# Output projection as three fp32r products, put between the next query and key projections; next input transposed between the last two banks of probabilities

**Profile.** One profiled execution on the slowest core, in us unless ns is written; L12 is line 12 of the kernel. 1 busy time (PEld: TensorE's weight loads), 2 busy tenths in 40 slices (PEclk: granted clock), 3 DMA queues, 4 the chain that ended last, 5 costly groups with the idle time before them and its releaser, 6 DMA issues.

```text
span 1445.3 us, 32369 instructions
## 1 busy us (share of the span) xinstructions
PE 1364.8 (94%) x11669; PEld 1238.4 (86%) x11733; DVE 1134.5 (78%) x2732; ACT 1016.0 (70%) x3245; POOL 357.8 (25%) x684
## 2 busy tenths in 40 slices
PE   7999999999989998899999999999999999999984
PEld 6888888888879997789988989888898898888973
DVE  5787778776768776678888888888888888888764
ACT  5788777778865555667677777777777777777743
POOL 2212222222226664103122121221212212221111
PEclk9999999999999999999999999999999999999997
DMA  7500000000000000000000000000000000000000
GB/s 248 175 2 2 2 2 2 2 2 2 2 1 2 1 2 1 1 1 2 16 8 16 9 8 16 9 15 9 9 16 9 13 11 9 16 9 9 16 15 22
DMA packets 23999, 25.68 MB, mean 18 GB/s; under 512 B 1952, under 2 KB 23200, under 8 KB 23712
## 3 DMA queue, kind: packets, MB, share of 16 engines
q1 hardware_dynamic: 23120, 23.54, 5.0%
q10 hardware_dynamic: 720, 0.07, 0.0%
HBM read 15.21 MB, written 8.39 MB: 16 GB/s over the span
## 4 chain that ended last, share of the span: by engine, by line
PE 63%; ACT 27%; DVE 4%; issue 4%; DMA 0%; POOL 0%; SPq 0%; ACTq 0%; DVEq 0%; POOLq 0%
ACT probs L1003 12%; PE bank L1529 10%; PE bank L1501 7%; PE bank L1514 4%; PE bank L1298 4%; PE bank L1602 3%; PE bank L1561 3%; PE bank L1415 2%; PE bank L1406 2%; PE bank L1461 2%; PE bank L1463 2%; PE bank L1462 2%; PE bank L1619 2%; ACT em L1148 2%; PE bank L1449 2%
## 5 line engine op out<-in xcount | busy, mean ns | idle before, releaser
L1003 ACT ACTIVATE probs<-bank,negtop 128x128 f32<-128x128 f32 x512 | 185.8, 415 | 48.4 <-DVE negtop L717 48.4
L1529 PE MATMUL bank<-wout_hi,headsT_hi 128*128 128x258 f32 x512 | 153.9, 301 | 0.0
L1529 PE MATMUL bank<-wout_lo,headsT_hi 128*128 128x258 f32 x512 | 145.0, 283 | 0.0
L1529 PE MATMUL bank<-wout_hi,headsT_lo 128*128 128x258 f32 x512 | 144.7, 283 | 0.0
L309 POOL TENSOR_TENSOR var_eps<-mv,eps_tile 128x2 f32<-128x2 f32 x96 | 35.5, 370 | 435.2 <-DVE mv L295 435.2
L1514 PE MATMUL bank<-probsT,whs 128*128 128x128 f32 x1024 | 138.0, 279 | 0.2 <-ACT probsT L1175 0.2
L1003 ACT ACTIVATION_READ_ACCUMULATOR probs<-bank,negtop 128x1 f32 x512 | 130.1, 254 | 0.0
L1514 PEld LDWEIGHTS bank<-probsT,whs 128*128 128x128 f32 x1024 | 126.1, 194 | 0.9 <-ACT probsT L1175 0.4
L783 DVE TENSOR_TENSOR headsT_lo<-em,headsT_hi 128x512 fp32r<-128x512 f32 x128 | 110.9, 866 | 6.6 <-ACT headsT_hi L1155 5.5
L533 POOL TENSOR_TENSOR var_y<-mv_y,eps_tile 128x2 f32<-128x2 f32 x32 | 6.8, 212 | 436.4 <-DVE mv_y L907 436.4
L325 ACT ACTIVATE h<-x_all,shift,rstd 128x256 f32<-128x256 f32 x192 | 105.1, 599 | 7.4 <-POOL shift L315 7.4
(11 more groups left out here) (250 smaller groups left out, 4554.1 us busy)
## 6 DMA issues: line engine op xcount, KB each, us to landing
x_all<-in_x SPq DMA_DIRECT2D x32, 256.0 KB, 2.9
out_x<-x_all SPq DMA_DIRECT2D x32, 256.0 KB, 2.1
wh<-in_L_gnn_W_heads SPq DMA_DIRECT2D x2, 512.0 KB, 9.0
a_heads<-in_L_gnn_a_heads SPq DMA_DIRECT2D x1, 1024.0 KB, 11.8
wout<-in_L_gnn_W_out SPq DMA_DIRECT2D x1, 1024.0 KB, 11.5
raw<-in_L_gnn_W SPq DMA_DIRECT2D x1, 512.0 KB, 4.4
ffn<-in_L_gnn_w SPq DMA_DIRECT2D x2, 256.0 KB, 7.1
probsT<-in_L_gnn_Wq SPq DMA_DIRECT2D x1, 256.0 KB, 3.5
```

The source lines that it names most:

```text
L1003: last = nc.scalar.activation(probs[:, r, i, :], bank[4 + r][:, i * N:(i + 1) * N], ACT.Exp, bias=negtop0[:, r, i:i + 1], scale=float(DH) ...
L1529: last = nc.tensor.matmul(bank[5 + c][:, 0:D + 2], src[:, i, o, c, :], w[:, k, :], start=(k == 0 and src is headsT_hi and w is wout_hi), s ...
```

**Old kernel.**

| what | us |
| --- | --- |
| median of 3 runs | 1449.07 |
| lowest and highest | 1445.91 and 1451.52 |
| the profiled execution, and its span | 1447.07, 1445.3 |
| PE busy | 1364.8 (94%) |
| DVE busy | 1134.5 (78%) |
| ACT busy | 1016.0 (70%) |
| one step of the first layer, from the end of the scores (249.24) to the next (261.73) | 12.49 |
| granted PE clock in that step, as a share of full speed | 1.00 |

**Reference program.**

```python
def _L0_gnn_ref(h, adj, Wq, bq, Wk, bk, Wv, bv, Wo, bo):
    q = split_heads(h @ Wq.T + bq)
    k = split_heads(h @ Wk.T + bk)
    v = split_heads(h @ Wv.T + bv)
    scores = jnp.einsum('bhqd,bhkd->bhqk', q, k) / sqrt(32)
    scores = jnp.where(adj == 0, -jnp.inf, scores)
    attn = jax.nn.softmax(scores, axis=-1)
    out = jnp.einsum('bhqk,bhkd->bhqd', attn, v)     # heads joined again to 256
    return out @ Wo.T + bo
...
    h = jnp.maximum(_layernorm(x, axis=-1), 0.0)
    x = x + _L0_gnn_ref(h, adj, ...)
    # then, in the same form: a graph layer, a four-head graph attention with a feed-forward part, a one-head graph attention
```

**Patch.** The output projection's input `att0T` and its weight `woT` are split in high and low parts, and the product becomes three fp32r products. PE computes it for group g-2 (`o`) after the query projection of group g and before the key projection; it stood at the end of the step before. DVE makes the two parts of `att0T` between `top(1)` and `top(2)`, and adds the result to `x` at the beginning of the next step, where it stood at the end of the step. PE transposes the next group's `h` before `probs_T(3)`, where it stood after it.

```diff
--- before.py
+++ after.py
@@ -187,7 +187,6 @@
                 sb_0 = taker(layer0)
                 wqT_hi, wqT_lo, wkT_hi, wkT_lo, wvT_hi, wvT_lo = [
                     sb_0(f"w{w}T_{part}", [N, KC, D], F32R) for w in "qkv" for part in ("hi", "lo")]
-                woT = sb_0("woT", [N, KC, D])
                 hT_hi = sb_0("hT_hi", [N, KC, G, N], F32R)
                 hT_lo = sb_0("hT_lo", [N, KC, G, N], F32R)
                 qT = sb_0("qT", [N, KC, G, N])
@@ -225,6 +224,8 @@
         outT = probsT[:, 2].rearrange("p (k c) n -> p k c n", k=KC)
         y = probsT[:, 3].rearrange("p h n -> p (h n)").rearrange("p (c d) -> p c d", c=G)
         h_last = ffn1
+        att0T_hi, att0T_lo = outT_hi, outT_lo
+        woT_hi, woT_lo = (part[:, :, :, :].rearrange("p k c n -> p k (c n)") for part in (uT_hi, uT_lo))
         hT = ffn2[:, :, :].rearrange("p k (c n) -> p k c n", c=G)
 
         ident_loaded = sem("ident_loaded")
@@ -374,6 +375,7 @@
         rT_full = sem("rT_full")
         rT_ready = sem("rT_ready")
         aT_ready = sem("aT_ready")
+        aT_parts = sem("aT_parts")
         o_full = sem("o_full")
 
         hd_ready = sem("hd_ready")
@@ -580,7 +582,10 @@
 
             def value_bias():
                 dve.wait_ge(weights_T, 4)
-                nc.vector.tensor_copy(woT[:, :, :], bank[7][:, :].rearrange("p (c o) -> p c o", c=2)).then_inc(weights_dve, 1)
+                wo_rows = bank[7][:, :].rearrange("p (c o) -> p c o", c=2)
+                nc.vector.tensor_copy(woT_hi, wo_rows).then_inc(weights_dve, 1)
+                dve.wait_ge(weights_dve, 5)
+                nc.vector.tensor_tensor(woT_lo, wo_rows, woT_hi.bitcast(FP32), ALU.subtract).then_inc(weights_dve, 1)
                 dve.wait_ge(rows_loaded, ROWS_LOADED)
                 for c in range(KC):
                     last = nc.vector.tensor_scalar(bv_wide[:, c, :], ones[:, :], bv_c[:, c:c + 1], None, ALU.mult)
@@ -650,6 +655,7 @@
             def step0(at):
                 f, g, p = at.group(0)
                 b, gb, pb = at.group(1)
+                o, go, _ = at.group(2)
 
                 def probs_T(r):
                     dve.wait_ge(pT0_full, gb * 4 + r + 1)
@@ -657,6 +663,11 @@
                         dve.wait_ge(av_full, gb)
                     nc.vector.tensor_copy(probsT[:, r], bank[3][:, :].rearrange("p (k n) -> p k n", k=4)).then_inc(pT0_dve, 1)
 
+                if o:
+                    dve.wait_ge(o_full, go + 1)
+                    dve.wait_ge(pre[0].bias, go + 1)
+                    nc.vector.tensor_tensor(x_group(go), bank[3][:, :].rearrange("p (c d) -> p c d", c=G), x_group(go),
+                                            ALU.add).then_inc(pre[0].x, 1)
                 if f:
                     if not positive(g):
                         value_bias()
@@ -704,8 +715,6 @@
                 if b:
                     dve.wait_ge(av_full, gb + 1)
                     dve.wait_ge(rT_ready, gb + 1)
-                    if positive(gb):
-                        dve.wait_ge(o_full, gb)
                     nc.vector.tensor_tensor(att0T[:, :, :, :], bank[2][:, :].rearrange("p (k c n) -> p k c n", k=KC, c=G),
                                             rsumT[:, :, :, :], ALU.mult).then_inc(aT_ready, 1)
 
@@ -719,15 +728,21 @@
                 if f:
                     if positive(g):
                         dve.wait_ge(p0_ready, g * 4)
-                    for r in range(4):
-                        top(r)
+                    top(0)
+                    top(1)
+                if b:
+                    dve.wait_ge(aT_ready, gb + 1)
+                    if positive(gb):
+                        dve.wait_ge(o_full, gb)
+                    nc.vector.tensor_copy(att0T_hi[:, :, :, :], att0T[:, :, :, :]).then_inc(aT_parts, 1)
+                    dve.wait_ge(aT_parts, gb * 2 + 1)
+                    nc.vector.tensor_tensor(att0T_lo[:, :, :, :], att0T[:, :, :, :], att0T_hi[:, :, :, :].bitcast(FP32),
+                                            ALU.subtract).then_inc(aT_parts, 1)
+                if f:
+                    top(2)
+                    top(3)
                 if b and isinstance(gb, int) and gb == NG - 1:
                     low_weights1()
-                if b:
-                    dve.wait_ge(o_full, gb + 1)
-                    dve.wait_ge(pre[0].bias, gb + 1)
-                    nc.vector.tensor_tensor(x_group(gb), bank[3][:, :].rearrange("p (c d) -> p c d", c=G), x_group(gb),
-                                            ALU.add).then_inc(pre[0].x, 1)
 
             run_steps(dve, NG, step0, deepest=LATE_FIRST + 4 * H2 + 3)
             assert late_count[0] == LATE_DONE
@@ -1287,9 +1302,11 @@
 
             def value_bias():
                 pe.wait_ge(dve_setup, BV_DONE)
-                pe.wait_ge(weights_dve, 5)
+                pe.wait_ge(weights_dve, 6)
                 for k in range(KC):
-                    last = nc.tensor.matmul(bank[2][:, 0:D], bv_wide[:, k, :], woT[:, k, :], start=(k == 0), stop=(k == KC - 1))
+                    for part in (woT_hi, woT_lo):
+                        last = nc.tensor.matmul(bank[2][:, 0:D], bv_wide[:, k, :], part[:, k, :].bitcast(FP32),
+                                                start=(k == 0 and part is woT_hi), stop=(k == KC - 1 and part is woT_lo))
                 last.then_inc(weights_T, 1)
 
             def transpose_group(dst, src):
@@ -1359,6 +1377,16 @@
                         pe.wait_ge(weights_act, 1)
                         pe.wait_ge(weights_dve, 2)
                     project_T(bank[1], wqT_hi, wqT_lo).then_inc(q_full, 1)
+                if o:
+                    pe.wait_ge(aT_parts, go * 2 + 2)
+                    for c in range(G):
+                        for k in range(KC):
+                            for src, w in ((att0T_hi, woT_hi), (att0T_hi, woT_lo), (att0T_lo, woT_hi)):
+                                last = nc.tensor.matmul(bank[3][:, c * D:(c + 1) * D], src[:, k, c, :], w[:, k, :],
+                                                        start=(k == 0 and src is att0T_hi and w is woT_hi),
+                                                        stop=(k == KC - 1 and src is att0T_lo))
+                    last.then_inc(o_full, 1)
+                if f:
                     if not positive(g):
                         pe.wait_ge(weights_dve, 3)
                     project_T(bank[0], wkT_hi, wkT_lo).then_inc(k_full, 1)
@@ -1374,13 +1402,14 @@
                     values(1).then_inc(v_full, 1)
                 if b:
                     probs_T(2)
-                    probs_T(3)
                 n, gn, pn = at.group(-1)
                 if n:
                     pe.wait_ge(pre[0].h, gn + 1)
                     if positive(gn):
                         pe.wait_ge(k_ready, gn)
                     transpose_group(bank[0], h[:, pn]).then_inc(hT0_full, 1)
+                if b:
+                    probs_T(3)
                 if f:
                     if not positive(g):
                         value_bias()
@@ -1421,14 +1450,6 @@
                     pe.wait_ge(k_ready, g + 1)
                     scores(0)
                     scores(1)
-                if b:
-                    pe.wait_ge(aT_ready, gb + 1)
-                    for c in range(G):
-                        for k in range(KC):
-                            last = nc.tensor.matmul(bank[3][:, c * D:(c + 1) * D], att0T[:, k, c, :], woT[:, k, :],
-                                                    start=(k == 0), stop=(k == KC - 1))
-                    last.then_inc(o_full, 1)
-
             run_steps(pe, NG, step0)
```

**Estimate beforehand.** PE's wait for DVE's parts was to bound the first layer's step, 13.0 to 13.4 us against 12.49: 0.5 to 0.9 us more, over 32 steps 16 to 29 us. Forecast 1471 us, range 1458 to 1484.

**After the run.** Slower: a run takes 1.8% more time than it did.

| | before | after |
| --- | --- | --- |
| median, us | 1447.82 | 1474.45 |
| lowest to highest | 1445.05 to 1451.52 | 1473.88 to 1475.97 |
| span of the profiled execution | 1445.3 | 1472.1 |
| one step of the first layer, mean of 18 or 19 steps | 12.50 | 13.29 |
| PE, DVE, ACT busy over the span | 1364.8, 1134.5, 1016.0 | 1364.0, 1169.7, 1016.0 |

The ratio is 1.0182, 95% interval 1.0167 to 1.0198: 26.6 us slower. The forecast was 1471 us, with 1458 to 1484 as its range. The mean step is read from the chain of waits, as the distance between the starts of the scores' rows (144.90 to 384.19 us is 18 steps after, 148.05 to 385.55 us is 19 before). It grew by 0.79 us, and 32 steps of that are 25 us, so nearly all of the loss lies in the first layer's steps. PE did no more work in total (1364.0 against 1364.8 us busy).

The account below looks back on a forecast made before the run.

Parts of the forecast that it names:

- The wait lands on the path: PE, first layer's steps: it stands still 1.5 to 1.8 us for DVE's parts, with only 0.46 us of slack to absorb it.
- DVE's costs by analogy: DVE's making of the parts: subtraction 0.69 us like the same-shaped product at L624, copy 0.35 to 0.69 us.
- the moved transposes: PE's transposes of the next h, moved ahead of the wait for exp(3): 0.44 us less chain behind it.
- the sum: PE's first-layer step added up from the scores' end, parts through next scores: 13.0 to 13.4 us.
- the values: PE's value projection, between the second and third bank's transposes: 1.5 us of the step.
- the stretch from the masks through the scores: End of PE's step: masks, reciprocals, attention and scores, together 3.45 us.
- The forecast saving of 0.2 us: PE's output projection: 1.64 us before, 1.44 us as twelve fp32r products, which saves 0.2 us.
- The strongest counter-case: DVE's parts ready when PE's query projection is done: only the 0.44 us count, 14 us less, 1435 us; faster by over 0.5%: 5%.

**Why the prediction was right, and which of its terms were off.**

**The main cause.** In the kernel after, PE waits 1.28 us in every step of the first layer for the low part of the attention output. DVE is in order and makes it only behind the maxima of banks 0 and 1, so it comes 2.78 us behind the end of the scores (252.47 to 255.25), while PE has only the query projection to do until then and is through with it after 1.54 us (254.01). With the same instructions and only this wait taken away (the output product read another input, which was ready, so the true output projection is left out) the kernel took 1444.2 us, where the changed kernel takes 1474.5 and the kernel before 1447.5 to 1447.8. The wait costs 30 us, and the rest of the change gives back 3. In a step that is 0.96 us (13.29 to 12.33) and not 1.28, because DVE's maxima, the parts and the addition to `x` then set the step.

**The wait lands on the path.** The prediction said that PE had 0.46 us of slack in a step, its wait for the last of the four groups of exponentials (`exp(3)`), and that a wait of 1.5 to 1.8 us would go beyond it. The wait was 1.28 us, below that range: the parts came 2.78 us behind the scores and not 2.85 to 3.2, and the queries were done after 1.54 us and not 1.4. The slack vanished, as these exponentials ended 8.4 us behind the scores (260.89; the prediction had 8.7), ahead of PE's need, and PE became the only engine in the chain between DVE's parts and the next scores; the step went from 12.50 to 13.29 us. With the output product put behind the key projection, where the parts are just ready (252.19, with the product's start at 252.25), the kernel took 1448.9 us. So 1.4 us of other work for PE at that place was enough to be even with before.

**DVE's costs by analogy.** The subtraction was taken at 0.69 us from an operation of the same shape, and measured 0.69; the copy at 0.35 to 0.69, and measured 0.43. The Trainium skill, "VectorE: DVE Perf Modes", section "Mode 2×_2P — use both read ports for one tensor", has an fp32 copy inside SBUF run in a doubled mode that an operation on two tensors can't take; the trace agrees, with 0.43 us for the copy and 0.69 us for the subtraction of 128x512.

**Not the DVE work as such.** The prediction let DVE's 1.13 us of work on the parts count only through the wait. With the parts made at the same place but not read, and the product in fp32, the kernel took 1442.5 us, 6 us less than before. With the parts made ahead of the first maximum the kernel took 1465.6 us, 17 more than before, since the same work then delays the exponentials. So it is the place of this work, and what waits behind it, that costs.

**The term that was too large: the moved transposes.** Taking the transposes of the next h out of the stretch behind exp(3) was put at 0.44 us a step, 14 us in all. That move alone gave 1441.0 against 1448.5 us, 7.6 us, or 0.23 us a step. The transposes had covered DVE's copy of bank 3, which the next transposes into that bank wait for; these take 0.63 us now and not 0.44. That the copy is the reason is read from the timeline (their load of weights starts 0.12 us behind its end) and wasn't tested by itself. So the stretch from the masks' products through the scores was 3.7 us (262.08 to 265.77) where the sum had 3.45. In the changed kernel itself the move can have gained nothing: PE doesn't wait for `exp(3)` there, the transposes of h stand in the chain at their 0.44 us all the same, and the 0.2 us for the reciprocals come on top (an estimate from these rows; no run has the changed kernel without the move).

**The other terms of the sum.** The prediction added up PE's step from the end of the scores. Two terms came out below it: the parts came at 2.78 us, not 2.9 to 3.25, and the values took 1.43 us, not 1.5. Two came out above it: the output product took 1.70 us, not 1.55, as it starts on an idle PE, and the stretch from the masks through the scores 3.7, not 3.45. With all of them the sum is 13.3 us, inside the forecast 13.0 to 13.4. That the measured time fell so close to the forecast 1471 us is in part luck, owed to these opposite errors.

**The product of parts gains nothing in time.** Four fp32 products took 1.64 us before (249.09 to 250.73), 0.41 us each; a product of parts is streamed every 0.12 us, and twelve are needed, 1.44 us. The forecast saving of 0.2 us is too small where nothing is waited for: at the new place four fp32 products took 1.73 us, and the twelve took 1.42 us in the kernel whose product read a ready input (248.16 to 249.58, from end to end). The changed kernel's 1.70 us holds the start on an idle PE. Yet with the unsplit product the kernel took 1442.5 us, a ratio of 0.9955 to before, and with the twelve on a ready input 0.9973, so 0.3 us less of PE's work in a step made no kernel faster. The Trainium skill, "FP8 and Floating Point Precision", section "TensorE Precision Notes", has a true fp32 product go through the array four times. The trace agrees roughly, as 0.41 us is 3.4 times 0.12. By that count three products of parts save a quarter (an estimate from that section); measured were 0.31 of 1.73 us, 18%.

**The strongest counter-case** was that the parts are ready when the queries are done, with 1435 us. Its condition didn't hold, by 1.28 us in each step. Its price was also off: with that condition granted the kernel took 1444.2 us and not 1435, for the transposes gave only 0.23 us, and PE then waits 0.28 us in a step for DVE, which has the four maxima and the parts to do before it empties bank 3 into `x`.

**What to carry to other kernels.**

When a product is split in parts, first place the instructions that make the parts in the order of the engine that makes them, and count from the last event that this engine waits for; then put at least as much independent work between that event and the product. Here exchanging two products (keys ahead of the output product) was worth 26 us, while the split itself saved PE 0.3 us a step at most, and no time. When the largest wait is gone, look at the chain again: here it went through DVE's own work, and only three quarters of the wait came back. Before moving work out of the critical stretch, look at what it covers there: what waits for a bank to be copied out will show up in its place.

**What was not expected of the hardware.**

- A product whose load of weights isn't done ahead costs PE about 0.1 us more, with or without a visible wait. Behind the wait of 1.28 us load and product start together at 255.29, and the second product comes 0.23 us later (255.52) where the following ones are 0.12 us apart. With the keys first PE doesn't stand still, but the load starts only with the product (252.25), and the second comes 0.22 us later (252.47). With the parts made ahead of all maxima the load starts at 260.43, 0.12 us before the product, and the second comes 0.11 us after the first (260.66). Four transposes took 0.63 us where their load started late and 0.44 us in an unbroken stream.
- A PSUM bank shared by short tenants makes new waits wherever its users are moved. Bank 3 holds two banks' transposes, the reciprocals' transposes and the output product in turn; the wait for DVE to empty it was 0.44 us with the keys ahead of the output product, and it kept that kernel at 12.50 us a step, where 12.27 was reached with the transposes alone moved.
